# Linear attention between two feed-forward layers: causal blocks of 128 tokens changed to sub-chunks of 64

## The diff under test

- The mask is 64 x 64, once in each half of the partitions. A step takes 256 tokens (two chunks of 128, each of two sub-chunks of 64), so there are 4 steps in place of 8 chunks. Only the diagonal 64 x 64 blocks of the scores are made, by matmuls of 32 array rows by 64 columns that move 128 columns; `values` uses tiles of 64 rows by 32 columns that move 64 columns, the two sub-chunks into two banks.
- There is a state every 64 tokens: `key_value_products` makes one for each whole chunk and one for its first 64 tokens, and GpSimd sums them in 11 adds in place of 6. `past` and `values` are separate calls.
- All masking is VectorE's (8 instructions of 128 x 1024 elements in place of 13, with 3 more on GpSimd and 3 copies on ScalarE before).
- The factor O_UP moves from the normalisation to the copy of the reciprocals.
- The banks, and the order of calls on each engine, differ throughout. Warm-up matmuls keep their number (19 and 2) and all stand before the first transpose; `count_flags` stands just before the last part of the down product, and `decide` behind the last residuals.

```diff
+SC_BANK = ((1, 2, 4, 5), (2, 3, 0, 1), (5, 6, 0, 1), (1, 2, 3, 4))
+NUM_BANK = ((4, 5), (2, 3), (6, 7), (6, 7))
+CHECK_BANK = 7
+
+
+STEPS = 4
+COPIED = ()
+MASKED = tuple(s for s in range(STEPS) if s not in COPIED)
+
+PAST_ADDS = (1, 4, 8, 11)
...
-        scores = sb("scores", [P, 2, 4, KE, 2, P])
-        state = sb("state", [P, N_CH - 1, KE, 2, D])
+        scores = sb("scores", [P, 2, 4, KE, 2, 2, SUB])
+        state = sb("state", [P, 2 * N_CH - 1, KE, 2, D])
...
+        def all_masks():
+            return causal[:, :].unsqueeze(1).unsqueeze(1).broadcast_to([P, 2, 8, SUB])
+
+        def numerators(n):
+
+            low, high = NUM_BANK[n // 2]
+            both = ps[:, low:high + 1:high - low, 0:PAIR].rearrange("p j (f c q) -> p f c j q", f=KE, c=2)
+            return both[:, :, n % 2]
+
+        def by_sub_chunk(tile):
+            return tile.rearrange("p f (j q) -> p f j q", j=2)
 
         def v_pair(h, t, f, g):
 
...
+            def add_first_states(b):
+
+                at = b * N_ADD
+                pool.wait_ge(ku_masked, b * 2 + 1)
+                add_to(middle(1), after(0))
+                add_to(after(1), after(0))
+                pool.wait_ge(state_done, at + 2)
+                add_to(after(2), after(1))
+                pool.wait_ge(state_done, at + 3)
+                add_to(state[:, 4:7:2], state[:, 3:6:2])
+                add_to(after(3), after(2))
+
...
-            def mask_low(b, n):
-                dve.wait_ge(s_done, b * N_CH + (n + 1))
-                if n > 1:
-                    dve.wait_ge(pv_done, b * N_CH + (n - 1))
-                nc.vector.tensor_tensor(half_scores(n, 0), pair_of_banks(SC_BANK[n], 0),
-                                        causal[:, :].unsqueeze(1).unsqueeze(1).broadcast_to([P, 2, 4, P]),
+            def mask_low(b, s):
+                dve.wait_ge(s_done, b * STEPS + (s + 1))
+                if s > 1:
+                    dve.wait_ge(pv_done, b * STEPS + s - 1)
+                nc.vector.tensor_tensor(half_scores(s, 0), pair_of_banks(SC_BANK[s], 0), all_masks(),
                                         ALU.mult).then_inc(low_masked, 1)
 
-            def mask_high(b, n):
-                dve.wait_ge(s_done, b * N_CH + (n + 1))
-                if n > 1:
-                    dve.wait_ge(pv_done, b * N_CH + (n - 1))
-                nc.vector.tensor_tensor(half_scores(n, 2), pair_of_banks(SC_BANK[n], 2),
-                                        causal[:, :].unsqueeze(1).unsqueeze(1).broadcast_to([P, 2, 4, P]),
+            def mask_high(b, s):
+                dve.wait_ge(s_done, b * STEPS + (s + 1))
+                if s > 1:
+                    dve.wait_ge(pv_done, b * STEPS + s - 1)
+                nc.vector.tensor_tensor(half_scores(s, 2), pair_of_banks(SC_BANK[s], 2), all_masks(),
                                         ALU.mult).then_inc(high_masked, 1)
 
             def mask_states(b, h):
 
-                own_n = T - h
+                own_n = 2 * T - h
                 dve.wait_ge(ku_done, b * 2 + (h + 1))
                 nc.vector.tensor_tensor(
-                    state[:, T * h:T * h + own_n].rearrange("p m f v e -> p (m f) v e"),
+                    state[:, 2 * T * h:2 * T * h + own_n].rearrange("p m f v e -> p (m f) v e"),
                     ps[:, ST_BANK[h], 0:own_n * KE * QUAD].rearrange("p (m v e) -> p m v e", v=2, e=D),
                     parity[:, :].unsqueeze(1).unsqueeze(3).broadcast_to([P, own_n * KE, 2, D]),
                     ALU.mult).then_inc(ku_masked, 1)
...
-                dve.wait_ge(pv_done, b * N_CH + (n + 1))
+                dve.wait_ge(pv_done, b * STEPS + (n // 2 + 1))
                 if split and n > 1:
 
                     dve.wait_ge(o_lo_done, b * N_CH + (n - 1))
                 if not split and n >= T:
                     dve.wait_ge(op_done, b * N_VP + (n % T // 2 + 1))
-                nc.vector.scalar_tensor_tensor(
-                    out=o32[:, :, n % 2, :] if split else oT[:, :, tok],
-                    in0=ps[:, NUM_BANK[n], 0:KE * P].rearrange("p (f q) -> p f q", f=KE),
-                    scalar=O_UP if split else 1.0, in1=rden[:, n % T],
-                    op0=ALU.mult, op1=ALU.mult).then_inc(o_done, 1)
+                nc.vector.tensor_tensor(by_sub_chunk(o32[:, :, n % 2, :] if split else oT[:, :, tok]),
+                                        numerators(n), by_sub_chunk(rden[:, n % T]), ALU.mult).then_inc(o_done, 1)
 
             def attention_residual(split, b, h, i):
                 dve.wait_ge(b_out_added, b * 2 + (h + 1))
...
                     for f in range(KE):
                         for g in range(4):
                             rows = slice(QUAD * g, QUAD * g + QUAD)
-                            col, at = f * P + QUAD * g, (c * KE + f) * QUAD
+                            col, at = f * P + QUAD * g, ((2 * c + 1) * KE + f) * QUAD
+                            nc.tensor.matmul(ps[rows, ST_BANK[h], at:at + QUAD],
+                                             k_tok[:, c, col:col + QUAD], v_pair(h, c, f, g),
+                                             start=(c == 0 and f == 0), stop=True, skip_group_check=True)
+                for c in range(T):
+                    for f in range(KE):
+                        for g in range(4):
+                            rows = slice(QUAD * g, QUAD * g + QUAD)
+                            col, at = f * P + QUAD * g, (2 * c * KE + f) * QUAD
                             last = nc.tensor.matmul(ps[rows, ST_BANK[h], at:at + QUAD],
-                                                    k_tok[:, c, col:col + QUAD], v_pair(h, c, f, g),
-                                                    start=(c == 0 and f == 0), stop=True, skip_group_check=True)
+                                                    k_tok[0:SUB, c, col:col + QUAD], v_pair(h, c, f, g)[0:SUB],
+                                                    start=False, stop=True, skip_group_check=True)
                 last.then_inc(ku_done, 1)
 
-            def score(b, n):
-                h, tok = chunk(n)
-                if n % T == 0:
+            def tokens_of(s, c, j):
+
+                first = (s % 2) * PAIR + c * P + j * SUB
+                return slice(first, first + SUB)
+
+            def score(b, s):
+                h = s // 2
+                if s % 2 == 0:
                     pe.wait_ge(even_q_done, b * 4 + (2 * h + 2))
                     pe.wait_ge(odd_q_done, b * 4 + (2 * h + 2))
                     pe.wait_ge(kq_done, b * N_PROJ + (4 * h + 4))
                 for f in range(KE):
-                    for g in range(4):
-                        rows = slice(QUAD * g, QUAD * g + QUAD)
-                        last = nc.tensor.matmul(ps[:, SC_BANK[n][g], f * PAIR:f * PAIR + PAIR],
-                                                kT[rows, h, f, tok], qz[rows, h, f, :, tok],
-                                                start=True, stop=True)
+                    for c in range(2):
+                        at = (f * 2 + c) * 2 * SUB
+                        for g in range(4):
+                            rows = slice(QUAD * g, QUAD * g + QUAD)
+                            for j in range(2):
+                                tok = tokens_of(s, c, j)
+                                last = nc.tensor.matmul(ps[SUB * j:SUB * j + SUB, SC_BANK[s][g], at:at + 2 * SUB],
+                                                        kT[rows, h, f, tok], qz[rows, h, f, :, tok],
+                                                        start=True, stop=True)
                 last.then_inc(s_done, 1)
 
-            def past_and_values(b, n):
-                h, tok = chunk(n)
-                pe.wait_ge(low_masked, b * N_CH + (n + 1))
-                if n in COPIED:
-                    pe.wait_ge(copy_masked, b * len(COPIED) + COPIED.index(n) + 1)
+            def past(b, s):
+
+                h = s // 2
+                pe.wait_ge(ku_masked, b * 2 + (h + 1))
+                pe.wait_ge(state_done, b * N_ADD + PAST_ADDS[s])
+                for f in range(KE):
+                    for c in range(2):
+                        n = 2 * s + c
+                        at = (f * 2 + c) * SUB
+                        for j in range(2):
+                            if n == j == 0:
+                                continue
+                            tok = tokens_of(s, c, j)
+                            first = f == 0 and (c == 0 or (s == 0 and j == 0))
+                            for g in range(4):
+                                rows = slice(QUAD * g, QUAD * g + QUAD)
+                                nc.tensor.matmul(ps[rows, NUM_BANK[s][j], at:at + SUB],
+                                                 state[rows, 2 * n - 1 + j, f].rearrange("p v e -> p (v e)"),
+                                                 qT[rows, h, f, tok], start=first, stop=False, skip_group_check=True)
+
+            def values(b, s):
+
+                h = s // 2
```

(130 more changed lines are left out.)

457 lines of the change are left out of this document (177 added, 280 removed).

## The computation

```python
q_prime = jax.nn.elu(q) + 1.0
k_prime = jax.nn.elu(k) + 1.0
kv_cumsum = jnp.cumsum(jnp.einsum('bhld,bhle->bhlde', k_prime, v), axis=2)
context = jnp.einsum('bhld,bhlde->bhle', q_prime, kv_cumsum)
norm = jnp.einsum('bhld,bhld->bhl', q_prime, jnp.cumsum(k_prime, axis=2))
output = context / (norm[..., None] + EPS)          # then @ out_w + out_b
...
h = jax.nn.silu(gate) * up                          # FFN: 256 -> 768 -> 256
...
x = x + 0.5 * _L0_ffn_ref(_layernorm(x), w_gate, w_up, w_down)
x = x + _L0_attn_ref(_layernorm(x), qkv_w, qkv_b, out_w, out_b)
x = x + 0.5 * _L0_ffn_ref(_layernorm(x), w_gate, w_up, w_down)
```

## Where the time went without the edit

| what | value |
|---|---|
| time, median of 3 (range) | 141.53 us (141.43 to 142.0) |
| span of the profiled execution, slowest core (all cores) | 137.9 us (136.8 to 137.9) |
| busy: TensorE, VectorE, ScalarE, GpSimd | 126.7, 110.2, 70.7, 73.9 us |
| TensorE busy, 60 to 70, 70 to 80, 80 to 90, 90 to 100 us | 10.00, 10.00, 9.86, 8.70 us |
| VectorE busy in the same stretches | 7.44, 8.87, 8.12, 8.06 us |
| GpSimd busy in the same stretches | 7.77, 8.00, 7.98, 3.58 us |
| mean granted TensorE clock | 0.996 |
| chain that ended last: TensorE, VectorE, ScalarE | 72%, 11%, 6% |

### Its profile

How to read it: one execution, slowest core, us unless ns; L and a number is a source line. 1 busy time by engine, 2 the same in 40 slices (tenths; PEclk the granted TensorE clock), 3 DMA queues, 4 the chain that set the end, 5 groups by cost and what they waited for, 6 DMA issues and landing times.

```text
span 137.9 us, 3375 instructions; the slowest of 8 cores (136.8 to 137.9 us)
## 1 busy us (share of the span) xinstructions
PE 126.7 (92%) x1299; PEld 79.3 (58%) x1299; DVE 110.2 (80%) x244; ACT 70.7 (51%) x127; POOL 73.9 (54%) x88
## 2 busy tenths in 40 slices
PE   6999999989997999899999999978999999999930
PEld 2345467644655666554787876755564575556720
DVE  6795896999996779984879997889567889988740
ACT  4075845566656599668894204622436275435300
POOL 2000779806767476699769649852394552263000
PEclk9999999999999999999999999999999999999998
DMA  3999998000000000000000000000000000013031
GB/s 103 214 256 302 155 62 256 29 0 0 0 0 7 0 2 0 0 5 0 5 0 7 5 0 5 0 5 0 5 0 0 0 0 5 0 56 97 2 114 58
DMA packets 4837, 6.04 MB, mean 44 GB/s; under 512 B 464, under 2 KB 3792, under 8 KB 4816
## 3 DMA queue, kind: packets, MB, share of 16 engines
q1 hardware_dynamic: 4672, 5.64, 17.6%
q10 hardware_dynamic: 144, 0.13, 0.3%
HBM read 4.72 MB, written 1.05 MB: 42 GB/s over the span
## 4 chain that ended last, share of the span: by engine, by line
PE 72%; DVE 11%; ACT 6%; DMA 3%; issue 2%; POOL 1%; SPq 0%; DVEq 0%; ACTq 0%; POOLq 0%
PE ps L1242 24%; PE ps L1311 13%; PE ps L1332 12%; PE ps L1428 6%; PE ps L1455 6%; DMA xr<-x 3%; PE ps L1449 3%; DVE xT L857 2%; PE ps L1260 2%; PE ps L1381 2%; PE ps L1282 1%; ACT elu_e L539 1%; DVE xn L766 1%; ACT elu_e L544 1%; PE ps L1401 1%
## 5 line engine op out<-in xcount | busy, mean ns | idle before, releaser
L395 POOL TENSOR_TENSOR hT<-h,hT 128x512 f16<-128x512 f32 x19 | 23.6, 1244 | 32.1 <-ACT hT L521 31.6
L514 ACT ACTIVATE silu<-ps 128x512 f32<-128x512 f32 x24 | 14.2, 594 | 19.0 <-PE ps L1311 17.7
L1332 PE MATMUL ps<-wd,hT 128*128 128x256 f16 x184 | 23.4, 273 | 0.5 <-DVE hT L877 0.5
L1311 PE MATMUL ps<-xT,wg 128*128 128x512 f16 x92 | 23.6, 379 | 0.0
L1242 PE MATMUL ps<-xT,wu 128*128 128x512 f16 x92 | 23.6, 379 | 0.0
L1332 PEld LDWEIGHTS ps<-wd,hT 128*128 128x128 f16 x184 | 17.8, 98 | 6.7 <-DVE hT L877 1.0
L868 DVE SCALAR_TENSOR_TENSOR h<-ps,silu 128x512 f32<-128x512 f32 x23 | 15.6, 685 | 5.2 <-PE ps L1242 3.4
L521 ACT ACTIVATE hT<-h 128x512 f16<-128x512 f32 x23 | 14.3, 626 | 5.8 <-DVE h L868 5.8
L1242 PEld LDWEIGHTS ps<-xT,wu 128*128 128x128 f16 x92 | 9.0, 98 | 9.3
L1311 PEld LDWEIGHTS ps<-xT,wg 128*128 128x128 f16 x92 | 8.9, 98 | 8.3 <-issue 0.2
L1242 PE MATMUL ps<-xT,wqkv 128*128 128x512 f16 x48 | 11.5, 379 | 0.8 <-DVE xT L857 0.8
(11 more groups left out here) (122 smaller groups left out, 226.7 us busy)
## 6 DMA issues: line engine op xcount, KB each, us to landing
xr<-x SPq DMA_DIRECT2D x4, 256.0 KB, 7.1
wg<-w_gate SPq DMA_DIRECT2D x3, 256.0 KB, 6.8
wu<-w_up SPq DMA_DIRECT2D x3, 256.0 KB, 6.9
wd<-w_down SPq DMA_DIRECT2D x1, 768.0 KB, 10.2
wqkv<-w_qkv SPq DMA_DIRECT2D x1, 768.0 KB, 15.0
out<-xr SPq DMA_DIRECT2D x3, 256.0 KB, 2.7
wo<-w_out SPq DMA_DIRECT2D x1, 256.0 KB, 15.9
bv<-b_v SPq DMA_DIRECT2D x1, 128.0 KB, 10.8
```

Source lines behind the costliest of these rows:

```text
L395: nc.gpsimd.tensor_tensor(hT16[:, s // KF, s % KF, 1, :], h32[:, n % 2, :], hT16[:, s // KF, s % KF, 0, :], ALU.subtract).then_inc(h_lo_do ...
L514: nc.scalar.activation(silu[:, n % 2, :], ps[:, GATE_BANK[n], :], ACT.Silu, scale=W_SCALE / XN_UP).then_inc(silu_done, 1)
L1311: last = nc.tensor.matmul(ps[:, GATE_BANK[n], :], stationary, moving, start=(i == 0), stop=(i == len(terms) - 1))
L1332: last = nc.tensor.matmul(dst, part, (wd16 if split else wd)[:, k, :], start=(k == 0 and r == 0 and t % 2 == 0), stop=(k == KF - 1), skip_ ...
```

## Measured

New time over old: 1.102, so slower.

The change made the kernel slower: 156.49 us (155.46 to 156.81, 4 runs) against 141.72 us (141.43 to 142.0, 4 runs) for the kernel before beside it, a ratio of 1.102 with a 95% interval of 1.098 to 1.106. The prediction was 136.5 us. Timings in which one die ran at a lower clock than the other are left out of all ratios.

A forecast was written before the change was run, and what follows sets the result against it. The prediction took TensorE to set the pace from 55 to 98 us. From 141.5 us it took 4.0 us for shorter TensorE work and 1.0 us for a mask wait, giving 136.5 us, range 133.5 to 140.0.

The forecast's parts named there:

- TensorE's saving goes into the end almost whole, unless a new wait takes it back: From 55 to 98 us TensorE sets the pace, so its time saved there shortens the kernel nearly in full, barring new waits.
- the 4.0 us forecast: TensorE's scores, values, past and states together were to fall from 23.7 to 19.7 us.
- 12.5 ns as the cost of the smallest records, taken from the states: In the attention, floor per record: 512 value records were to take 6.4 us, 240 state records 3.0 us.
- eight tiles side by side, 18 to 20 ns a score record: In the attention's scores, 256 records of half the columns were to take 5.0 us, against 9.2 us for 128.
- the named way to the other side, tiles that do not overlap: Rival: tiles sharing array columns stay four side by side; scores and values take 20 us, time near 145 us; slower 0.09.
- the new orders elsewhere count as zero: Outside the attention, new orders and the later decision cost nothing; the feed-forward stages are full of matmuls whose number stays.
- VectorE and GpSimd lose their masks and stay behind: VectorE loses five masks, 6.1 us, GpSimd three, 7.1 us; this only keeps both behind the shortened TensorE.
- the 6 us forecast: VectorE was to lose five masks of 1.22 us, 6.1 us of its work.
- about 1 us from a mask wait that goes away: In the chain from 55 to 98 us, most of one 1.22 us mask wait was to vanish, saving about 1 us.

## Looking back

### Why the prediction was wrong

**The main cause.** TensorE ran out of instructions. The change turns 1299 matmul records into 1939, each with a weight load, and puts the short ones close together; in the dense stretches TensorE then stands still after 256 instructions, on all cores at nearly the same places, for 8.1 to 10.8 us in all (9.9 us on core 7), where the kernel before lost 0.6 us to one wait that the profile gives no reason for. Each of these stops ends 1.3 to 1.65 us after a 16 KB packet of the queue that brings instructions has ended. With the scores, past and values merged to half as many matmuls that move the same columns (the second chunk's own keys, state and values left out), and every order, bank and wait kept, the ratio to before fell from 1.102 to 1.031, about 10 of the 14 to 15 us; on core 7 the stops were 7.4 of the 9.1 us that its span lost. With the scores, past and values matmuls of the kernel before cut in two and nothing else changed, stops of the same kind came up (1.6 to 2.7 us) and the kernel took 3.6 to 4.1 us more. With 44 more records put ahead of the changed kernel's work, five of the seven stops of core 0 fell 43 or 44 records earlier in it. In the densest stretches 256 instructions took 3.3 to 4.0 us from one resumption to the next (3.89 and 3.71 us on core 7), while TensorE worked them off in about 2.

The Trainium skill (Runtime: NRT & Kernel Launch, Instruction fetch mechanics) says that an engine's instructions are refilled in blocks of 16 KiB, 256 instructions, by a queue of the sequencer's own. The period of 256 and the packets of about 16 KB agree. It also calls the cost of crossing a block "mostly hidden"; that holds for the kernel before, where no stop follows such a packet, and not here, where a crossing cost up to 2.5 us, and the measurement decides.

**The clock.** Behind the stops TensorE was granted less than its full clock: in 84 to 90 us on core 7 it was busy for 2.33 of 6 us, and the clock was 0.67 there and 0.76 in the next 6 us, that is, partly at the lower level of 1.2 GHz, against 1.00 in before. The mean was 0.902 to 0.956 against 0.986 to 0.997; merged, it was 0.952 to 0.969. The Trainium skill (TensorE: Matmul & The Clock Gate, Part 1: The HAM clock gate) says that the throttled state is the default and activity releases it; the trace agrees in kind: from 96 to 102 us the clock was back at 1.00.

**Step: TensorE's saving goes into the end almost whole, unless a new wait takes it back.** This failed, through the clause that it set aside. The busy time of scores, values, past and states did fall, from 23.7 us to 21.6 us on core 2, and a wait that is no wait for another engine took five times as much (10.0 us). Against the 4.0 us forecast, TensorE's whole busy time on core 7 fell by 1.3 us (126.7 to 125.4 us), part of it run at the lowered clock.

**Step: 12.5 ns as the cost of the smallest records, taken from the states.** This is the step that hid the cause. It was read from bursts of 64 and 48 records with longer work around them, in the kernel before; as a sustained rate it can't be had. 256 instructions in 3.9 us are 128 records at 30 ns each, so, as an estimate, the 512 records of the values alone need some 15 us of supply unless longer matmuls stand between them. The sum should have been done twice, once by columns and once by instructions per stretch.

**Step: eight tiles side by side, 18 to 20 ns a score record.** Right as busy time. At full clock 64 score records took 1.14 to 1.21 us (about 18 ns each); on core 2 the 512 value records were busy for 6.6 us (predicted 6.4), past 5.2 (5.3), states 3.3 (3.0). Only the scores came out well above, 6.5 us against 5.0, with part of them at the lowered clock (0.50 from 88 to 90 us on core 2). So the named way to the other side, tiles that do not overlap, is not what happened, although its 145 us lay on the right side.

**Step: the new orders elsewhere count as zero.** This failed too, by a smaller and less certain amount. The first projections of the attention were put ahead of the last down products of the first feed-forward layer, and one projection of v behind the fourth layer norm's transposes, so that the fourth layer norm begins later against TensorE's other work: TensorE waited 4.6 us on core 7 for xn, the normalised input, there; in the kernel before it did not wait there. Its four xn instructions took 5.6 us beside GpSimd's clearing of v_tok and additions, against 2.3. With the clearing moved to its place in the kernel before they took 4.0 us, and the kernel stood at 1.105 of before, unchanged. With the projection of v put back ahead as well, the wait was split over three smaller ones (0.4, 1.4 and 1.6 us), and the kernel stood at about 1.10. So the hold-up by GpSimd is shown and its price at the end is not; no run removed the whole wait, and how the last 4 us (1.031 with the merged matmuls) divide between the remaining stops of 2 to 4 us, this wait and the clock behind both stays open.

**Step: VectorE and GpSimd lose their masks and stay behind.** VectorE's busy time fell from 110.2 to 106.9 us and GpSimd's from 73.9 to 66.5 us. The masks did save VectorE the 6 us forecast (15.8 to 9.8 us), but the xn instructions took 4.2 us more in all (7.6 to 11.8 us). Nothing of it reached the end, since TensorE stood still for lack of instructions.

**Step: about 1 us from a mask wait that goes away.** This term had little behind it. The chain that ended last held one mask of 1.22 us, but TensorE's own waits in the attention of the kernel before (core 7) were three of 0.6 us, for kT, for o and the one without a reason, and none for the masked scores.

### What to carry to other kernels

Before matmuls are cut into smaller tiles, count instructions as well as columns, stretch by stretch: here 256 TensorE instructions (128 matmul records with their weight loads) could not be had faster than one lot in 3.3 to 4.0 us, so a stretch of short fp32 matmuls needs longer ones mixed in, or fewer and wider ones. Idle time marked "issue" inside a group without a semaphore, at an even count of instructions, and at the same place on every core, is the sign of it; the instruction queue's packets, here 1.3 to 1.65 us ahead of each resumption, confirm it. A short burst's cost per instruction is no sustained rate.

### What the runs showed of the hardware

- Where matmuls were short and dense, TensorE stopped after every 256 instructions, counted from the program's start: shifting the program by 44 records moved most of the stops by 43 or 44 records. One stop took up to 2.5 us.
- Instructions came in packets of about 16 KB, which took 0.9 to 1.4 us each on core 7 in the attention. In the densest stretch a packet started 1.0 to 1.2 us after TensorE had resumed from the stop before, and TensorE resumed 1.3 to 1.65 us after the packet had ended.
- With stops of 2.0 and 1.65 us in it, the stretch from 84 to 90 us on core 7 had a granted clock of 0.67, and the next 6 us 0.76; in the kernel before with its matmuls cut in two, the clock of core 0 kept 1.00 around a stop of 1.3 us.
- Four VectorE instructions of 128 x 256 fp32 from SBUF to SBUF took 2.3 us with one GpSimd addition beside them, 4.0 us beside two additions and a multiplication, and 5.6 us with four memsets beside them as well.
